# SyncE stores layer 0's rows ahead of y, with a new order of work on every engine

### What is the reference?

```python
# layer 0: 16 heads of 16, each token sees three neighbouring context rows (idx - 1, idx, idx + 1)
q = rmsnorm(x) @ Wq.T;  kn = rmsnorm(ctx);  k = kn @ Wk.T;  v = kn @ Wv.T
w = square(relu(q . k / sqrt(16)));  w = where(|pos - idx| <= 1, w, 0)
x1 = x + (w / max(sum(w), 1e-6)) . v @ Wo.T
# layer 1: 16 heads of 64, each token sees all 120 context rows
q = rmsnorm(x1) @ wq;  k = ctx @ wk;  v = ctx @ wv
y = x1 + softmax(q . k) . v @ wo
```

### Which lines change?

SyncE's list has the store of layer 0's rows ahead of the store of y; the next loads keep their place between the store of y and the next store of rows, and are now written at the start of the following slot. GpSimd's, ScalarE's, VectorE's and TensorE's lists are laid out anew, and the slot begins at another point of the cycle. The banks are taken in a new order. The sum of x and layer 0's output (residual0) gets a wait for the result that still reads its buffer. No step is added or removed. In ScalarE's, VectorE's and TensorE's lists below only the new order is shown (of VectorE's its end); the lines taken out are those of the lists above.

```diff
--- before.py
+++ after.py
-TURNS = [("w0", -2, 1), ("q_3", -1, 0), ("oT", 0, 1), ("oW", 0, 1), ("v_0", 0, 0), ("xT", 0, 0), ("v_1", 0,
-         1), ("q_0", 0, 0), ("q_1", 0, 1), ("w1", -1, 0), ("q_2", 0, 1)]
+TURNS = [("q_2", -1, 1), ("q_3", -1, 0), ("v_0", 0, 1), ("w0", -2, 1), ("w1", -2, 0), ("oT", 0, 1), ("oW", 0,
+         1), ("v_1", 0, 0), ("xT", 0, 1), ("q_0", 0, 1), ("q_1", 0, 0)]
...
             def slot(s, u, kind):
                 live = lambda stage: 0 <= kind - stage < NB
+                if 0 <= kind - 1 < NB - 2:
+                    next_inputs(s - 1, 1 - u)
+                if live(-1):
+                    store_kv(s + 1, 1 - u)
                 if live(2):
                     store(s - 2)
-                if live(-1):
-                    store_kv(s + 1, 1 - u)
-                if 0 <= kind - 0 < NB - 2:
-                    next_inputs(s, u)
             slots(sp, slot)
             sp.wait_ge(y_out, 16 * NB)
...
             def slot(s, u, kind):
                 live = lambda stage: 0 <= kind - stage < NB
-                if live(0):
-                    rows_ready(s, u)
-                if live(2):
-                    normalise(s - 2, 3)
-                if live(0):
-                    gather_rows(u)
                 if live(2):
                     normalise(s - 2, 4)
-                if live(0):
-                    split_xT(s, u)
-                if live(1):
-                    root1(s - 1)
-                if live(2):
                     normalise(s - 2, 5)
                     normalise(s - 2, 6)
+                if live(-1):
+                    row_numbers(s + 1, 1 - u)
+                if live(2):
                     normalise(s - 2, 7)
                 if live(-1):
                     split_ctxT(s + 1, 1 - u)
                 if live(1):
                     normalise(s - 1, 0)
+                    normalise(s - 1, 1)
                 if live(-1):
                     root0(s + 1, 1 - u)
                 if live(1):
-                    normalise(s - 1, 1)
-                if live(-1):
-                    row_numbers(s + 1, 1 - u)
-                if live(1):
                     normalise(s - 1, 2)
+                if live(-1):
+                    rows_ready(s + 1, 1 - u)
+                if live(1):
+                    normalise(s - 1, 3)
+                if live(-1):
+                    gather_rows(1 - u)
+                    split_xT(s + 1, 1 - u)
+                if live(0):
+                    root1(s)
             slots(pool, slot)
...
             def slot(s, u, kind):
                 live = lambda stage: 0 <= kind - stage < NB
                 if live(2):
                     c_high(s - 2, 0)
                     pT_copy(s - 2, 3)
                 if live(1):
                     normed1(s - 1, 1 - u)
+                if live(2):
+                    exponentials(s - 2, 7)
                 if live(0):
                     layer0_q(s, u)
                 if live(1):
                     x1T_high(s - 1)
+                if live(-1):
+                    squares(s + 1, 1 - u)
+                if live(2):
                     pT_copy(s - 2, 4)
                 if live(1):
+                    k_high(s - 1, 1)
                     v_copy(s - 1, 1 - u, 1)
+                    q_high(s - 1, 0)
+                    q_high(s - 1, 1)
                 if live(2):
                     c_high(s - 2, 1)
                     pT_copy(s - 2, 5)
+                if live(1):
+                    exponentials(s - 1, 0)
                 if live(2):
                     pT_copy(s - 2, 6)
                 if live(1):
+                    q_high(s - 1, 2)
+                    exponentials(s - 1, 1)
                 if live(2):
                     c_high(s - 2, 2)
                     pT_copy(s - 2, 7)
                 if live(1):
+                    exponentials(s - 1, 2)
+                    pT_copy(s - 1, 0)
+                    q_high(s - 1, 3)
+                if live(0):
+                    v_copy(s, u, 0)
+                if live(1):
+                    pT_copy(s - 1, 1)
                 if live(2):
                     c_high(s - 2, 3)
                 if live(1):
+                    exponentials(s - 1, 3)
                 if live(-1):
                     kv_scaled(s + 1, 1 - u)
                 if live(0):
                     k_high(s, 0)
+                if live(1):
+                    exponentials(s - 1, 4)
+                if live(0):
+                    out_high(s)
+                if live(1):
+                    exponentials(s - 1, 5)
+                    pT_copy(s - 1, 2)
+                    exponentials(s - 1, 6)
+                if live(0):
+                    squares1(s, u)
             slots(act, slot)
...
             def residual0(c, u):
                 wait(dve, pe_oW, 1, c, 1)
+                wait(dve, y_done, 2, c - 2, 2)
                 wait_inputs(dve, c, u)
                 dve.tensor_tensor(x1[u][:, :, :].rearrange("p t d -> p (t d)"), turn_ps[BANK["oW"]][:, :],
                                   x_in[u][:, :, :].rearrange("p t d -> p (t d)"), ALU.add).then_inc(x1_done, 1)
...
                 if live(2):
                     result(s - 2, u, 0)
+                if live(0):
+                    k_low(s, 0)
+                    out_low(s)
+                if live(-1):
+                    xT_high(s + 1, 1 - u)
+                if live(1):
+                    recip(s - 1, 4)
+                    maxima(s - 1, 6)
                 if live(2):
                     result(s - 2, u, 1)
+                if live(0):
+                    residual0(s, u)
+                if live(1):
+                    recip(s - 1, 5)
+                    maxima(s - 1, 7)
+                    c_low(s - 1, 0)
+                if live(-1):
+                    key_products0(s + 1, 1 - u, 0)
+                if live(0):
+                    x1T_low(s)
+                if live(-1):
+                    key_sums0(s + 1, 0)
+                if live(1):
+                    recip(s - 1, 6)
+                if live(-1):
+                    key_products0(s + 1, 1 - u, 1)
+                if live(0):
+                    q_low(s, 0)
             slots(dve, slot)
...
             def slot(s, u, kind):
                 live = lambda stage: 0 <= kind - stage < NB
+                if live(1):
+                    scores(s - 1, 0)
+                    queries(s - 1, 2, s, kind)
+                    scores(s - 1, 1)
+                if live(2):
+                    probs_transposed(s - 2, 6)
+                    mix(s - 2, u, 2)
+                    probs_transposed(s - 2, 7)
+                if live(1):
+                    scores(s - 1, 2)
+                    queries(s - 1, 3, s, kind)
+                if live(0):
+                    values(s, u, 0, s, kind)
+                if live(1):
+                    scores(s - 1, 3)
+                    probs_transposed(s - 1, 0)
                 if live(2):
                     mix(s - 2, u, 3)
+                if live(1):
+                    probs_transposed(s - 1, 1)
+                    scores(s - 1, 4)
+                if live(2):
                     output(s - 2, 0, 0, s, kind)
+                    output(s - 2, 1, 0, s, kind)
                 if live(-1):
                     layer0_kv(s + 1, 1 - u)
                 if live(2):
                     output(s - 2, 0, 1, s, kind)
+                    output(s - 2, 1, 1, s, kind)
+                if live(1):
+                    scores(s - 1, 5)
+                if live(2):
+                    output(s - 2, 0, 2, s, kind)
                     output(s - 2, 1, 2, s, kind)
                     output(s - 2, 0, 3, s, kind)
                 if live(1):
+                    probs_transposed(s - 1, 2)
                 if live(2):
                     output(s - 2, 1, 3, s, kind)
+                if live(0):
+                    out_transposed(s, s, kind)
+                    keys(s, u, 1)
+                if live(1):
+                    scores(s - 1, 6)
+                if live(0):
+                    out_product(s, s, kind)
+                if live(1):
+                    probs_transposed(s - 1, 3)
                     mix(s - 1, 1 - u, 0)
+                    scores(s - 1, 7)
                 if live(-1):
                     layer0_q(s + 1)
+                if live(0):
+                    values(s, u, 1, s, kind)
+                    x1_transposed(s, s, kind)
+                if live(1):
                     probs_transposed(s - 1, 4)
                     mix(s - 1, 1 - u, 1)
+                if live(-1):
+                    keys(s + 1, 1 - u, 0)
+                if live(0):
                     queries(s, 0, s, kind)
                 if live(1):
                     probs_transposed(s - 1, 5)
                 if live(0):
                     queries(s, 1, s, kind)
             slots(pe, slot)
```

(131 more changed lines are left out.)

### What does the profiler show before the change?

One profiled execution on the slowest core, in us unless ns is written; L12 is line 12 of the kernel. 1 busy time (PEld: TensorE's weight loads), 2 busy tenths in 40 slices (PEclk: granted clock), 3 DMA queues, 4 the chain that ended last, 5 costly groups with the idle time before them and its releaser, 6 DMA issues.

```text
span 1237.8 us, 29032 instructions
## 1 busy us (share of the span) xinstructions
PE 1184.0 (96%) x9280; PEld 1053.2 (85%) x9280; DVE 827.3 (67%) x1618; ACT 918.4 (74%) x3309; POOL 498.5 (40%) x554
## 2 busy tenths in 40 slices
PE   1699999999999999999999999999999999999998
PEld 1588988888888888988888988888988888988886
DVE  2676766666766666766666766666766666766663
ACT  2487777877777877777877777877777877777775
POOL 1354434444434444434444434444434444434332
PEclk9899999999999999999999999999999999999999
DMA  7423122222112222112222122223112222122200
GB/s 234 131 85 93 45 67 78 93 92 92 43 65 76 92 92 92 44 64 76 92 92 92 42 67 76 92 92 92 44 64 76 92 92 92 43 66 76 69 10 18
DMA packets 55963, 96.99 MB, mean 78 GB/s; under 512 B 12652, under 2 KB 43116, under 8 KB 55928
## 3 DMA queue, kind: packets, MB, share of 16 engines
q0 software_dynamic: 9216, 50.34, 12.9%
q1 hardware_dynamic: 46712, 46.21, 11.6%
HBM read 80.25 MB, written 16.28 MB: 78 GB/s over the span
## 4 chain that ended last, share of the span: by engine, by line
PE 70%; POOL 12%; DMA 6%; issue 5%; DVE 2%; SPq 1%; ACT 0%; POOLq 0%; DVEq 0%; ACTq 0%
PE turn_ps L868 16%; PE turn_ps L1008 13%; PE score_ps L868 11%; PE c_ps L992 8%; PE g_ps L868 7%; PE pT_ps L979 7%; DMA kv_table<-kv 6%; PE g_ps L934 5%; POOL near L343 4%; POOL probs L357 4%; POOL xT_lo L315 3%; PE turn_ps L896 1%; SPq L271 1%; DVE y L720 1%; DVE o L671 1%
## 5 line engine op out<-in xcount | busy, mean ns | idle before, releaser
L357 POOL TENSOR_TENSOR probs<-probs,rsum 128x480 f32<-128x480 f32 x256 | 294.8, 1156 | 618.4 <-DVE rsum L714 546.1
L485 ACT ACTIVATE probs<-score_ps,neg_max 128x120 f32<-128x120 f32 x1024 | 356.1, 370 | 3.2 <-DVE neg_max L710 2.3
L495 ACT ACTIVATE pT_sb<-pT_ps 120x512 f32<-120x512 f32 x256 | 154.3, 603 | 101.1 <-PE pT_ps L979 101.1
L485 ACT ACTIVATION_READ_ACCUMULATOR probs<-score_ps,neg_max 128x1 f32 x1024 | 221.4, 216 | 0.0
L710 DVE TENSOR_REDUCE neg_max<-score_ps 128x4 f32<-128x480 f32 x256 | 164.6, 643 | 9.4 <-PE score_ps L868 8.3
L979 PE MATMUL pT_ps<-ident,probs 128*120 128x128 f32 x1024 | 155.2, 274 | 2.1 <-ACT pT_sb L495 1.1
L868 PE MATMUL turn_ps<-x1T_hi,w1q_hi 128*128 128x256 f32 x512 | 152.8, 298 | 0.1
L1008 PE MATMUL turn_ps<-w1o_hi,c_hi 128*128 128x256 f32 x512 | 149.3, 292 | 0.0
L868 PE MATMUL score_ps<-k_hi,q_hi 128*128 128x240 f32 x512 | 143.4, 280 | 1.5 <-ACT probs L485 1.0
L868 PE MATMUL turn_ps<-x1T_hi,w1q_lo 128*128 128x256 f32 x512 | 144.4, 282 | 0.0
L868 PE MATMUL turn_ps<-x1T_lo,w1q_hi 128*128 128x256 f32 x512 | 144.1, 281 | 0.0
(11 more groups left out here) (103 smaller groups left out, 2937.4 us busy)
## 6 DMA issues: line engine op xcount, KB each, us to landing
xT_in<-in_xT SPq DMA_DIRECT2D x32, 256.0 KB, 5.5
x_in<-in_x SPq DMA_DIRECT2D x32, 256.0 KB, 5.6
out<-y SPq DMA_DIRECT2D x32, 256.0 KB, 2.2
kv_table<-kv SPq DMA_DIRECT2D x32, 240.0 KB, 2.7
ctxT_in<-in_ctxT SPq DMA_DIRECT2D x32, 120.0 KB, 5.5
ctx_in<-in_ctx SPq DMA_DIRECT2D x32, 120.0 KB, 5.9
v_sb<-in_w1v SPq DMA_DIRECT2D x1, 1024.0 KB, 7.5
near<-in_w1q SPq DMA_DIRECT2D x1, 1024.0 KB, 9.8
```

The costliest lines, as they stand in the source:

```text
L357: pool.tensor_tensor(p, p, rsum[:, g % 4, :].unsqueeze(2).broadcast_to([P, HG, CTX]), ALU.mult).then_inc(norm_done, 1)
L485: last = act.activation(probs[g % 4][:, h, :], score_ps[g % 2][:, h * CTX:(h + 1) * CTX], ACT.Exp, bias=neg_max[:, g % 4, h:h + 1], accum_ ...
L495: act.activation(pT_sb[0:CTX, hg % 2, :, t * P:(t + 1) * P], pT_ps[0:CTX, :].rearrange("p (h n) -> p h n", h=HG), ACT.Copy).then_inc(pT_do ...
```

### How fast was the old version?

| what | before |
|---|---|
| time, median of 3 runs (lowest to highest) | 1241.75 us (1240.89 to 1242.01) |
| the profiled execution: its time, its span | 1239.62 us, 1237.8 us |
| TensorE matmuls busy | 1184.0 us, 96% of the span |
| ScalarE, VectorE, GpSimd busy | 918.4, 827.3, 498.5 us |
| TensorE busy from 0 to 30 us, 30 to 60, 60 to 90 | 4.49, 19.29, 28.50 us |
| TensorE busy from 120 to 600 us, 600 to 1150 | 475.35, 544.28 us |
| loads of x and of the context: median from issue to landing | 5.6, 5.9 us |

### Did it help?

The edit cost 0.99% of the run time.

The changed kernel takes 1253.82 us (median; 1250.1 to 1257.14), the kernel before 1241.59 us in the same series. The ratio is 1.0099, with a 95% interval of 1.0076 to 1.0122: slower by 1%, where 1230 us, a gain, was forecast. The profiled execution took 1250.1 us.

A forecast was written before the change was run, and what follows sets the result against it. The prediction took TensorE to bound the kernel: 1241.75 us, less 10.4 us of waits ahead of layer 0's query product and perhaps 1 us in the fill, is about 1230 us, 8 times in 10 between 1223 and 1241.

The forecast's parts named there:

- The store of the rows as the head of the wait: SyncE stores y before layer 0's rows, delaying TensorE's first layer-0 query product; rows stored first leave about 2.2 us sooner.
- The gain is bounded by the wait: 10.4 us: TensorE's 27 waits outside the fill, 0.39 us each ahead of layer 0's query product, limit the gain to 10.4 us.
- 1241.75 - 10.4 - 1 is about 1230: Whole kernel: the time before, less 10.4 us of waits and perhaps 1 us in the fill, gives about 1230 us.
- The strongest way to the other side: Slow loads stall ScalarE's next-batch squares; about 1 us reaches TensorE in some 30 batches, about 1260 us; slower by over 0.2%: 0.13.
- the gather starts earlier: The gather, said to share the loads' queues, also starts earlier, making the stall of ScalarE on slow loads less likely.
- Perhaps 1 us in the fill: In the fill the first value product can run while TensorE stands idle, gaining perhaps 1 us.

### Why was the prediction wrong?

The main cause: the new order moved the place where ScalarE's loop branches back, and the loop with it. ScalarE's instructions are fetched in packets of 8 KB, which are blocks of 128; by the places inferred for these blocks, the loop lay over three of them before the change and lies over four now. Its target had to be fetched again at each of 12 branches, with only 0.84 us of work left on the engine (606.31 after 605.47 us). ScalarE stood still for 38.0 us, and this cost 25.8 us: with 58 idle instructions ahead of the loop, and no order changed, the changed kernel takes 1228.05 us instead of 1253.82, and the instruction queue 16 packets instead of 76. With the branch six steps earlier in ScalarE's order and the loop still over four blocks, the queue takes 76 packets again, but the time is 1227.77 us.

- **The store of the rows as the head of the wait: right.** The prediction said that SyncE's store of y held up layer 0's rows, and with them TensorE's first query product. With the two stores exchanged and nothing else changed in the kernel before, the time is 1223.98 us against 1241.4, and TensorE is busy without a break from 120 to 1150 us.
- **"The gain is bounded by the wait: 10.4 us": mis-sized.** The swap alone brought 17.4 us. The wait is counted from the modelled end of the last matmul. From start to start that step was 0.75 to 0.85 us in most batches where 0.23 is usual, and the first matmul behind the pause takes 0.08 us more to the next one (0.20 instead of 0.12); summed over the trace that makes some 17 us.
- **"1241.75 - 10.4 - 1 is about 1230": the step that failed.** The sum held nothing for the new slot of ScalarE, whose branch back was not looked at; its fetches cost 25.8 us. In the traces every other batch step of the changed kernel is 36.47 us, below the 37.1 of before, and those with a branch are 37.7 to 39.3. Of the 12 standstills of 3.2 us on average, 2.0 reach TensorE (23.8 us in all, by the steps). The Trainium skill, page "Runtime: NRT & Kernel Launch", section "Instruction fetch mechanics", says that a taken branch whose target lies outside the engine's current window of instructions forces a fetch by DMA before execution goes on. The trace agrees: 3.0 to 4.6 us from the branch to the next instruction where the target is fetched, 0.24 us in the kernel before. That section of the Trainium skill has an engine's instruction buffer refilled in blocks of 16 KiB. The packets of ScalarE's queue here have 8 KB, and a shift of its loop by 128 instructions, half of such a block, left the kernel at 1250.43 us with 78 packets, while one by 58 cured it. So here the measured 8 KB decides.
- **"The strongest way to the other side": the right engine, another cause.** It was that the loads land 5.9 us after their issue and ScalarE's squares of the next batch stall on them, about 1260 us. The last load landed after 3.6 us, and those squares waited 6.0 us in all. That the gather starts earlier was right and goes with it: its packets ended 2.0 us behind the issue of the first load (607.68 after 605.68 us) where it was 5.7 us before (641.67 after 636.00). But it does not share the loads' queue: the gather's packets are on q0, the loads' on q1, and what they share is the 16 DMA engines. ScalarE did stall, but at its branch.
- **"Perhaps 1 us in the fill": wrong.** The fill grew by 5.5 us in the profile. The new order with the refetching cured keeps about 4 us of it: 1228.05 us against 1223.98 for the swap alone. VectorE's key product ahead of the low half of x1's transpose was not the reason: with the two exchanged, in the kernel with the refetching cured, the time was 1227.92 us, and the wait had moved to ScalarE's copy of the values. Nor does TensorE's granted clock account for these 4 us: its mean from 30 to 60 us was 0.85 of full speed with the refetching cured and 0.83 with the swap alone. What holds the fill up is open.

Apart from the swap, the new order gains nothing in the steady state: its batches take 36.48 us with the refetching cured, those of the kernel before with the swap alone 36.51. So that the cured kernel, at 1228.05 us, comes out near the forecast 1230 is partly luck: it gained 17 us instead of 10.4 in the batches and lost some 4 us in the fill instead of gaining 1.

### What carries over to other kernels?

When a change moves the cut of a loop's body (the place where it branches back), or the code ahead of the loop, look at the branch of each engine in the trace: how long it is from the branch to the next instruction, what is still queued there, and how many packets the instruction queue moves against the kernel before. Put the cut behind a step that leaves a few microseconds of work queued on that engine; then even a loop whose target is fetched again costs little: 1.5 us where four exponentials and two copies were queued, 25.8 where only the squares of x1 were left. Read a wait of TensorE from start to start of its matmuls, since the idle time shown understates it, and try the one edit that the waits ask for by itself before an order is laid out anew.

### What was not expected?

- Whether a loop of 316 to 319 instructions is fetched again on ScalarE depends on where it lies: 16 or 17 packets on the instruction queue over three blocks of 128 instructions, 76 to 78 over four. The blocks' places are inferred, and all eight kernels fit them. The kernel before was near the edge: 32 instructions more ahead of its loop took it to 76 packets.
- The same refetching costs 25.8 us in one place and 1.5 us in another (1242.92 against 1241.4 us, the kernel before with its loop shifted by 32).
- The fetch is slower, and varies more, where the branch falls together with data transfers. From the branch to the next instruction it is 3.0 to 4.6 us in the changed kernel, whose gather and next loads keep the DMA engines 0.96 busy there (605.47 to 609.33 us). It is 2.4 to 2.6 us in the kernel before with its loop shifted by 32, at 0.01 (591.98 to 594.54), and 2.4 to 2.8 us with the branch moved, at 0.35 (587.64 to 590.41). That the transfers are the reason was not tried.
- A standstill for a fetch has no name of its own among the waits: in the changed kernel it is shown as "issue", and with the branch moved it was put down to VectorE.
